# Two long attentions: key tiles in twos on TensorE, a third pair of score banks in the last chunk, and half of a copy on ScalarE

**Trace summary.** One profiled execution on the slowest core, in us unless ns is written; L12 is line 12 of the kernel. 1 busy time (PEld: TensorE's weight loads), 2 busy tenths in 40 slices (PEclk: granted clock), 3 DMA queues, 4 the chain that ended last, 5 costly groups with the idle time before them and its releaser, 6 DMA issues.

```text
span 556.2 us, 12269 instructions
## 1 busy us (share of the span) xinstructions
PE 519.2 (93%) x4974; PEld 322.0 (58%) x4974; DVE 376.7 (68%) x911; ACT 295.5 (53%) x373; POOL 116.1 (21%) x201
## 2 busy tenths in 40 slices
PE   8989999999978999998999999999798899999888
PEld 3845566568724555654555478745574355556566
DVE  6864462785786889757659998365567967883253
ACT  2777887234565766861527881221223647668411
POOL 3212120107688849102000200001000000000000
PEclk9999999999999999999999999999999899999999
DMA  7645648078240000000135930009902500000000
GB/s 193 176 125 151 175 119 366 2 217 203 59 138 2 2 2 2 2 3 2 67 125 232 377 143 1 1 34 280 224 4 85 255 1 3 2 1 2 3 0 4
DMA packets 18411, 52.60 MB, mean 95 GB/s; under 512 B 4345, under 2 KB 13418, under 8 KB 17386
## 3 DMA queue, kind: packets, MB, share of 16 engines
q1 hardware_dynamic: 17940, 50.91, 29.5%
q0 software_dynamic: 416, 0.92, 0.6%
HBM read 34.99 MB, written 14.71 MB: 89 GB/s over the span
## 4 chain that ended last, share of the span: by engine, by line
PE 60%; DVE 26%; ACT 4%; issue 4%; POOL 3%; SPq 1%; DMA 0%; DVEq 0%; ACTq 0%; POOLq 0%
PE psum L1487 10%; PE psum L1473 9%; PE psum L1462 4%; PE psum L864 4%; PE psum L2001 3%; PE psum L873 3%; PE psum L324 2%; PE psum L3276 2%; PE psum L3251 2%; PE psum L542 2%; PE psum L2028 2%; POOL rstd L266 2%; DVE experts L3443 2%; ACT ring L980 2%; DVE wide L3477 2%
## 5 line engine op out<-in xcount | busy, mean ns | idle before, releaser
L324 PE MATMUL psum<-ones 128*128 128x512 f32 (+3 forms) x196 | 75.0, 495 | 0.3 <-ACT experts L1224 0.3
L266 POOL TENSOR_TENSOR rstd<-rstd,minus_half 64x1 f32<-64x1 f32 x20 | 11.2, 558 | 291.8 <-DVE rstd L274 291.8
L1590 ACT ACTIVATE ring<-psum,l3x_gain_columns 128x1024 f32<-128x1024 f32 x49 | 54.4, 1114 | 22.5 <-PE psum L1473 22.4
L1590 ACT ACTIVATE ring<-psum,l1x_gain_columns 128x1024 f32<-128x1024 f32 x49 | 54.4, 1114 | 21.5 <-PE psum L1473 21.4
L1487 PE MATMUL psum<-ring,values 128*32 128x128 f32 x1568 | 62.7, 279 | 0.4 <-ACT ring L1590 0.4
L980 ACT ACTIVATE ring<-psum,l0x_key_scale 128x1024 f32<-128x1024 f32 x49 | 52.2, 1114 | 5.7 <-PE psum L864 5.7
L1487 PEld LDWEIGHTS psum<-ring,values 128*32 128x32 f32 x1568 | 37.0, 109 | 28.1 <-issue 24.0
L324 PEld LDWEIGHTS psum<-ones 128*128 128x128 f32 x196 | 33.2, 189 | 27.2 <-issue 24.5
L1699 DVE TENSOR_REDUCE l3x_tops<-psum 128x1 f32<-128x448 f32 x64 | 36.9, 619 | 9.2 <-PE psum L1462 9.1
L1699 DVE TENSOR_REDUCE l1x_tops<-psum 128x1 f32<-128x448 f32 x64 | 36.8, 619 | 9.2 <-PE psum L1462 9.1
L864 PE MATMUL psum<-l0x_Q_stack,wide 96*128 96x256 f16 x196 | 28.7, 273 | 2.1 <-ACT ring L980 2.1
(11 more groups left out here) (747 smaller groups left out, 977.2 us busy)
## 6 DMA issues: line engine op xcount, KB each, us to landing
wide<-keys_aside SPq DMA_DIRECT2D x54, 224.0 KB, 3.8
experts<-in_experts SPq DMA_DIRECT2D x1, 4608.0 KB, 13.9
experts<-in_experts SPq DMA_DIRECT2D x1, 4096.0 KB, 15.1
keys_aside<-experts SPq DMA_DIRECT2D x7, 448.0 KB, 2.8
ring<-in_ctx_tiles SPq DMA_DIRECT2D x1, 2352.0 KB, 10.8
scores_aside<-wide SPq DMA_DIRECT2D x2, 1120.0 KB, 4.4
experts<-in_experts SPq DMA_DIRECT2D x1, 2048.0 KB, 9.2
ctx_t<-in_ctx_t SPq DMA_DIRECT2D x3, 672.0 KB, 7.8
```

The lines of the kernel that those rows point to most:

```text
L266: nc.gpsimd.tensor_tensor(out, base, exponent, ALU.pow).then_inc(*mem.pool_done.mark(event))
L324: mem.nc.tensor.matmul(mem.psum[:, bank, 0:n * 128], mem.ones[:, :], spread(mem.ones[:, :], 1, [128, n, 128]), start=True, stop=True)
L1590: nc.scalar.activation(probs[:, t % PROBS, :].rearrange("p (b n) -> p b n", b=2), ps[:, pair:pair + 2, :], ACT.Exp, scale=exp_gain[:, :]). ...
```

**Timings so far.**

| what | value |
|---|---|
| measured time, median of 3 runs | 558.53 us (557.59 to 559.23) |
| profiled execution, its span | 556.2 us |
| TensorE (PE) busy | 519.2 us, 93% |
| VectorE (DVE) busy | 376.7 us, 68% |
| ScalarE (ACT) busy | 295.5 us, 53% |
| GpSimd (POOL) busy | 116.1 us, 21% |
| chain that ended last, by engine | PE 60%, DVE 26%, ACT 4% |
| the same chain, by line | `weigh` L1487 10%, `scores` L1473 9%, `later_scores` L1462 4% |
| exponentials of the second cross attention (L1590) | 49 of 1114 ns, 54.4 us busy, 21.5 us idle ahead of them, waiting for PE |
| exponentials of the fourth cross attention (L1590) | 49 of 1114 ns, 54.4 us busy, 22.5 us idle ahead of them, waiting for PE |
| granted TensorE clock | 1.00 throughout both attentions |

**Task.**

```python
# x: (1, 64, 128), context: (1, 6272, 96), 16 heads of 8
q = x @ Wq.T + bq
k = context @ Wk.T + bk
v = context @ Wv.T + bv
attn = jnp.einsum('bihd,bjhd->bhij', q, k) * SCALE
attn = jax.nn.softmax(attn, axis=-1)
out = jnp.einsum('bhij,bjhd->bihd', attn, v)
out = out.reshape(B, NQ, IN_DIM)
return out @ Wo.T + bo
...
x = x + _L1_xattn_ref(_layernorm(x, axis=-1), ctx_768, ...)
...
x = x + _L3_xattn_ref(_layernorm(x, axis=-1), ctx_768, ...)   # the same mathematics, other weights
```

**Patch.** TensorE now takes the tiles of a chunk in twos: the scores of two tiles, with units between and around them by a fixed table, and then both `weigh`. In the last chunk (tiles 35 to 48) scores rotate through three bank pairs, the third made of two single banks that no unit needs any more, and the product that turns the rescaling factors always uses the remaining single bank. The factors are turned at the group of tiles 39 and 40 instead of at tile 38. ScalarE copies the second half of each turned maximum, with an instruction of its own ahead of its exponentials (before exponential 0, 20 and 34); VectorE keeps the first half. Two semaphores are merged into one.

```diff
@@ -80,6 +80,9 @@
 ASIDE_SENDS = 5
 EARLY_UNITS = {1: "KKK" "K" "VKVVK" "VKV" "KK" "KV", 3: "VV" "V" "V" "VVV" "V" "V" "VV" "V"}
 MAX_SUPERS = [3, 2, 2]
+UNITS_AROUND = {0: (3, 1, 1), 1: (1, 2, 2), 2: (0, 2, 2), 3: (0, 2, 2), 4: (0, 2, 2), 5: (0, 2, 2), 6: (0, 2, 1),
+                7: (0, 2, 1), 9: (0, 1, 3), 10: (0, 3, 0), 11: (1, 2, 2), 12: (1, 2, 2), 13: (1, 2, 2),
+                14: (1, 2, 2), 15: (1, 2, 2)}
 BIAS_ROW = 4096.0
...
@@ -1261,12 +1264,19 @@
         halves = range(2 * starts[k] // TPS, 2 * ends[k] // TPS)
         later.append([(next(numbers), n, at, g, s) for at, n in enumerate(halves) for g in range(G) for s in range(2)])
 
-    beside = {t: [] for t in range(KT_TILES)}
-    for k in range(1, N_CHUNKS):
-        since, until = 0 if k == 1 else ends[k - 2] - 4, ends[k - 1] - 5
-        for i, unit in enumerate(later[k]):
-            beside[since + i * (until - since) // len(later[k])].append((k, *unit))
-    after_save = {k: next(unit for unit in beside[ends[k - 2]])[1] for k in range(2, N_CHUNKS)}
+    groups = [list(range(t, min(t + 2, ends[k]))) for k in range(N_CHUNKS) for t in range(starts[k], ends[k], 2)]
+    group_of = {t: i for i, group in enumerate(groups) for t in group}
+    around = [UNITS_AROUND.get(i, (0, 0, 0)) for i in range(len(groups))]
+    turns = {group_of[ends[k - 1] - 4]: k for k in range(1, N_CHUNKS)}
+    assert sum(map(sum, around)) == sum(map(len, later))
+    first_beside = {group_of[ends[k - 2]]: k for k in range(2, N_CHUNKS)}
+    after_save = {k: sum(map(sum, around[:i])) for i, k in first_beside.items()}
+    THIRD_BANK = 5
+    score_banks = [2 * (t % RING) for t in range(starts[-1])]
+    last_ring = [THIRD_BANK] + score_banks[-2:]
+    score_banks += [last_ring[(t - starts[-1]) % 3] for t in range(starts[-1], KT_TILES)]
+    last_user = [max([m for m in range(t) if score_banks[m] == score_banks[t]], default=None) for t in range(KT_TILES)]
+    FACTORS_BANK = 7
 
     ready = early.supers_of_values
     late_keys = list(range(LATE, HALVES))
@@ -1288,11 +1298,13 @@
     first_scores, first_taken, first_copied, first_folded = (
         sem("first_scores"), sem("first_taken"), sem("first_copied"), sem("first_folded"))
     slot_scores, slot_read = sem("slot_scores"), sem("slot_read")
-    top_ready, top_turned, q_ready = sem("top_ready"), sem("top_turned"), sem("q_ready")
-    factors_turned, scaled, tree = sem("factors_turned"), sem("scaled"), sem("tree")
+    top_ready, top_turned = sem("top_ready"), sem("top_turned")
+    q_ready = [sem("q_ready_by_dve"), sem("q_ready_by_act")]
+    turn_slots = [[2 * k + sum(map(len, later[:k + 1])) + b for b in range(2)] for k in range(N_CHUNKS)]
...
+    factors_turned, tree = sem("factors_turned"), sem("tree")
     STEPS = 5
-    scores_ready, probs_ready, pv_done, o_saved = (
-        sem("scores_ready"), sem("probs_ready"), sem("pv_done"), sem("o_saved"))
+    scores_ready, probs_ready, pv_done, saved_then_scaled = (
+        sem("scores_ready"), sem("probs_ready"), sem("pv_done"), sem("saved_then_scaled"))
...
                     for b in range(2):
-                        bank = slot((q_ready, 2 * k + b + 1))
+                        bank = slot((q_ready[b], k + 1))
                         for j in range(4):
                             last = nc.tensor.matmul(ps[:, bank, j * 128:(j + 1) * 128], turn[:, 4 * b + j, :],
                                                     ident16[:, :], start=True, stop=True)
@@ -1448,10 +1460,11 @@
 
                     pe.wait_ge(*dve_done.at("factor_rows"))
                     for c in range(N_CHUNKS - 1):
-                        bank = slot((scaled, c + 1))
+                        if c:
+                            pe.wait_ge(saved_then_scaled, N_CHUNKS - 1 + c)
                         for b in range(2):
                             last = nc.tensor.matmul(
-                                ps[:, bank, b * 128:(b + 1) * 128],
+                                ps[:, FACTORS_BANK, b * 128:(b + 1) * 128],
                                 factor_rows[:, c, 4 * b:4 * b + 4, :].rearrange("p i r -> p (i r)"), ident,
                                 start=True, stop=True)
                         last.then_inc(factors_turned, 1)
@@ -1464,11 +1477,12 @@
                                      start=True, stop=True).then_inc(slot_scores, 1)
 
...
+                    u, j, pair, k = t // TPS, t % TPS, score_banks[t], chunk_of[t]
                     pe.wait_ge(*stacked_with(u))
-                    pe.wait_ge(q_ready, 2 * k + 2)
-                    if t >= RING:
-                        pe.wait_ge(probs_ready, t - RING + 1)
+                    for by_one in q_ready:
+                        pe.wait_ge(by_one, k + 1)
+                    if last_user[t] is not None:
+                        pe.wait_ge(probs_ready, last_user[t] + 1)
                     for g in range(G):
                         last = nc.tensor.matmul(ps[:, pair + g // 2, (g % 2) * 256:(g % 2 + 1) * 256],
                                                 stack[0:STACK, u, g, j * 128:(j + 1) * 128],
@@ -1479,7 +1493,7 @@
                     k = chunk_of[t]
                     if t == starts[k]:
                         if k:
-                            pe.wait_ge(o_saved, k)
...
@@ -1505,20 +1519,21 @@
                 fill(mem, pe, 512, 0)
                 scores(0)
                 scores(1)
-                for t in range(KT_TILES):
-                    k = chunk_of[t]
-                    if t == 0:
-                        for _, *unit in beside[t]:
+                units = iter([unit for of_chunk in later for unit in of_chunk])
+                for i, group in enumerate(groups):
+                    for unit in islice(units, around[i][0]):
+                        later_scores(*unit)
+                    for t, count_after in zip(group, around[i][1:]):
+                        if t + RING < KT_TILES:
+                            scores(t + RING)
+                        for unit in islice(units, count_after):
                             later_scores(*unit)
-                    if t + RING < KT_TILES:
-                        scores(t + RING)
-                    if k + 1 < N_CHUNKS and t == ends[k] - 4:
-                        turn_top(k + 1)
-                    if k + 1 == N_CHUNKS and t == starts[k] + 3:
+                    if i in turns:
+                        turn_top(turns[i])
+                    if group[0] == starts[-1] + 4:
                         turn_factors()
-                    for _, *unit in beside[t] if t else []:
-                        later_scores(*unit)
-                    weigh(t)
+                    for t in group:
+                        weigh(t)
...
+                def second_half_of_top(k):
+
+                    act.wait_ge(top_turned, 2 * k + 2)
+                    bank = SLOTS[turn_slots[k][1] % len(SLOTS)]
+                    nc.scalar.activation(Q_stack[96:98, k, 2:4, :].rearrange("p g n -> p (g n)"), ps[96:98, bank, :],
+                                         ACT.Identity).then_inc(q_ready[1], 1)
+
+                second_half_of_top(0)
                 for t in range(KT_TILES):
+                    for k in range(1, N_CHUNKS):
+                        if t == ends[k - 1] - 1:
+                            second_half_of_top(k)
                     if N_CHUNKS > 1 and t == starts[-1] + 2:
                         act.wait_ge(*dve_done.at("below"))
                         nc.scalar.activation(factors[:, :, :], below[:, :, :], ACT.Exp, scale=exp_gain[:, :])\
                             .then_inc(*act_done.mark("factors"))
-                    pair = 2 * (t % RING)
+                    pair = score_banks[t]
...
@@ -1597,7 +1623,7 @@
                 if level == 1:
                     mem.state_kernel.pool_kernel(pool, [
                         (stacked, 16 * PER_STACK), act_done.at("Q_stack"), dve_done.at("Q_stack")],
-                        (q_ready, 4), dve_done.at("factor_rows"))
+                        (q_ready[0], 2), dve_done.at("factor_rows"))
...
-                    for b in range(2):
-                        dve.wait_ge(top_turned, 2 * k + b + 1)
-                        bank = SLOTS[next(slots) % len(SLOTS)]
-                        v.tensor_copy(Q_stack[96:98, k, :, :].rearrange("p g n -> p (g n)")[:, 512 * b:512 * b + 512],
-                                      ps[96:98, bank, :]).then_inc(q_ready, 1)
+                    dve.wait_ge(top_turned, 2 * k + 1)
+                    bank = SLOTS[next(slots) % len(SLOTS)]
+                    assert bank == SLOTS[turn_slots[k][0] % len(SLOTS)]
+                    v.tensor_copy(Q_stack[96:98, k, 0:2, :].rearrange("p g n -> p (g n)"), ps[96:98, bank, :])\
+                        .then_inc(q_ready[0], 1)
+                    next(slots)
 
                 def save(k):
 
                     dve.wait_ge(pv_done, ends[k])
-                    v.tensor_copy(saved[:, k, :], ps[:, O_BANK, 0:4 * T]).then_inc(o_saved, 1)
```

(31 more changed lines are left out.)

**After the run.** The kernel now needs 1.0% less time.

The changed kernel took 553.79 us (median of 4 runs, 551.84 to 561.45), the kernel before 558.42 us (median of 4, 557.59 to 559.23). The ratio is 0.9899, with a 95% interval of 0.9882 to 0.9916: about 1% faster, 4.7 to 6.6 us. The ratio leaves out the one disturbed execution of 561.45 us, whose granted clock was 0.975.

A forecast was written before the change was run, and what follows sets the result against it. The prediction took TensorE to set the pace in tiles with units and ScalarE without. Its terms, 3.8 + 1.6 + 0.8 - 1.9 = 4.3 us per attention, 8.6 us in both, gave 549.9 us, between 545.5 and 554.5 us.

The forecast's parts named there:

- The sum was 8.6 us: Both attentions together: 4.3 us saved in each, 8.6 us in both, with no later stage waiting for anything else.
- A passage is worth 0.27 us a pair: Tiles with units: removing every second TensorE passage around `weigh` saves 0.27 us a pair, 3.8 us an attention over fourteen pairs.
- Without units ScalarE sets 1.12 us a tile: Last chunk, tiles without units: eight exponentials in 8.93 us set the pace; saved TensorE work counts only where ScalarE waits.
- The third bank pair closes a gap of 0.8 us: Last chunk, factors turned: a third bank pair should close ScalarE's 0.90 us wait, saving 0.8 us an attention.
- the 0.90 us in which ScalarE waited while the factors were turned: Last chunk, turning of factors: ScalarE's idle time in the kernel before, expected to close for 0.8 us an attention.
- Sharing the copy: Turned maxima: sharing VectorE's copies frees about 1 us at the turned maximum and 0.6 us ahead of tile 0, per attention.
- 1.9 us taken off: Each attention: deduction of 1.9 us for three copies on ScalarE and VectorE nearly full in groups of five units.
- the prediction's 4.3 us: Each attention: the net saving forecast, 3.8 + 1.6 + 0.8 - 1.9 = 4.3 us.
- The prediction's counter-case: Seven groups of five units each 0.2 us slower, plus 2 us of ScalarE copies, no gains: 564 us; slower given chance 0.03.

**Why the prediction was right, and where its terms were not.**

The main cause is the one that the prediction named: TensorE sets the pace of both attention loops of the kernel before, every passage between `weigh` and the products of the other kind costs it time, and taking the tiles in twos halves the passages. With everything else of the change kept and only the twos undone, the kernel took 558.99 us, ratio to the kernel before 1.0007 (0.9984 to 1.0030), where the full change has 0.9899 (0.9882 to 0.9916); by the traces of the two loops, 5.6 of the 6.05 us went with the twos. The cause was right; where the gain would fall, and how much of it, was mostly not.

In the rows, weight loads of scores stand 0.20 us behind a `weigh`, and those of a `weigh` 0.20 to 0.37 us behind scores or units. `weigh` loads tiles of 32 columns in f32, scores and units tiles of 128 in f16. The factor products load 128 columns in f32, and directly behind scores no idle time stands ahead of them, so the type alone does not make the gap. The Trainium skill, in "TensorEngine Tiling (Array Packing)", section "Key Properties", says: "Changing tiling mode (not just tile) drains the TensorE". The traces fit that, with 0.25 us for a passage to and fro; no run changed the tile width alone.

The time, predicted as 549.9 us in a range of 545.5 to 554.5, came out at 553.79 us. The sum was 8.6 us; the two traces show 6.05 us, 2.34 in the second and 3.71 in the fourth attention. Its terms, one by one:

- **A passage is worth 0.27 us a pair, 3.8 us an attention, on fourteen pairs with units.** The size of one passage was nearly right, but only about a third of the 3.8 us came. Two tiles with four units went from 3.00 to 2.83 us. With VectorE's reductions halved the pair took 2.75 us, so the passage itself gives 0.25 us; the other 0.08 us goes to the three single banks, which VectorE empties more slowly than TensorE fills them within a pair (the last unit of a pair stood 0.26 us). Tiles 2 to 16 took 1.48 us less, but four of their units had moved ahead of them, and tiles 21 to 31 took 0.31 us less with one unit more. A further unit costs a pair 0.19 us (3.02 - 2.83), so for equal work I estimate gains of 0.7 and 0.5 us. Part of the rest was lost ahead of the turned maxima, where TensorE now stands 0.33 and 0.60 us instead of 0.19 and 0.18 us.
- **Without units ScalarE sets 1.12 us a tile, so nothing is gained there.** This step was wrong, and it hid a gain. Eight exponentials in 8.93 us looked like ScalarE at its limit, because one exponential lasts 1.114 us. But TensorE's cycle for one tile, 0.58 us of `weigh` with its passage and 0.54 us of scores with theirs, is 1.12 us as well, and each exponential was released by it. With two tiles at a time and three bank pairs the tiles come every 0.995 us, and six exponentials take 6.13 us: the first 1.12, each further one 1.00. That brought 0.8 us over tiles 31 to 37 in each attention, and from tile 39 to the end another 0.8 us: 1.25 us, less about 0.44 us (0.77 - 0.33) for the scores of one tile that the changed kernel has already done by then. At this pace TensorE (1.99 us a pair) and ScalarE (1.00 us an exponential) are level, and no run shows which of them would stop a further gain.
- **The third bank pair closes a gap of 0.8 us.** Right in sign, but for another reason and with a cost that I missed. With two pairs and the factors free of waits, a pair of tiles took 2.23 us again and tiles 29 to 48 took 21.29 us, against 19.85 us with three pairs: 1.44 us an attention. Neither part helps alone: with the third pair but single tiles the pace stayed at 1.12 us a tile.
- **The same term again, the 0.90 us in which ScalarE waited while the factors were turned.** The gap grew, to 2.32 us in the second attention. The third pair takes two of the three single banks, so both factor products go through one, and the second waits until VectorE has scaled with the first. The pairs around it lie 4.55 us apart in the second attention and 3.74 in the fourth; with both products in one bank and a single wait they lie 2.89 us apart, and the kernel took 549.80 us. So the wait cost 1.66 + 0.85 = 2.5 us by the traces. The diff showed it: the change adds a wait of TensorE on `saved_then_scaled` between the two products. I read the bank's new name and did not price the wait. In the second attention it is longer because VectorE has 3.72 us of other work ahead of its scaling.
- **Sharing the copy gives 0.6 us ahead of tile 0 and 1 us at the second maximum.** Far too much. With both halves on VectorE again the kernel took 553.45 us, not to be told from 553.79 us, and by its trace the sharing is worth 0.03 us in the second attention and 0.59 us in the fourth. At the second maximum it costs about 0.25 us, as ScalarE's copy stands behind two exponentials. The stretch around that maximum still became 1.18 us shorter, about 1.0 us for equal work, which the term would have had right by luck: in the kernel before, units had stood 0.69 and 0.51 us there for VectorE's copies, and the new table has no units beside those two tiles. Of two more runs with the new table, one with both copies on VectorE and one with the twos undone, the same stretch took 8.32 us (one unit fewer in it than before the change) and 8.26 us (three fewer), where it had been 9.76. That points to the table; no run changed it alone. At the start of the second attention, ScalarE had loaded the exponential's table 6 us early, in a stretch in which it had nothing to do; the new copy stands between the last other work and the exponentials, the load of 1.28 us moved behind it, and exponential 0 starts when the load ends (176.36 us) although its scores are under way from 175.19 us. The Trainium skill, in "ScalarE: Activation LUTs", section "What ACT_TABLE_LOAD costs", gives about 1283 ns for the load alone, and the trace agrees with 1.28 us.
- **1.9 us taken off for ScalarE's copies and a full VectorE.** No run measures this term by itself; it stood in for the losses above.

Put together by these estimates, each attention gained 1.2 us beside units, 1.0 us at the second maximum, 0.8 us in tiles 31 to 37 and 0.8 us behind tile 39, the fourth 0.5 us more at its start, and the factor turning took back 1.42 and 0.62 us: 2.4 and 3.7 us, against 2.34 and 3.71 us in the traces. That the prediction's 4.3 us came near is partly luck: passages and the copy were put too high, the unit-free tiles and the factor wait at nothing or with the wrong sign.

The prediction's counter-case, pairs of five units slower than before, did not come: 3.02 us against 1.50 + 1.69 = 3.19 us. Its 564 us does not come out of its own terms either: 7 x 0.2 + 2 us in each attention would give 565.3 us, and the 2 us counted once for both 563.3 us.

**What to carry over.**

Before calling an engine the limit because its instructions lie end to end, add up the cycle of the engine that feeds it: here both gave 1.12 us, and the feeder was the limit. When a change gives buffers to one use, look for the use that lost them, and price each new wait in the diff by what the awaited engine does at that time. Before putting a copy on ScalarE ahead of the first exponential, see where the table load will go.

**What was not expected of the hardware.**

Exponentials that are released one by one by TensorE take 1.116 us each (five in 5.58 us); queued ones, their scores ready before the one ahead has ended, add 1.00 us each (six in 6.13 us). The Trainium skill, "ScalarE: Activation LUTs", section "What ACT_TABLE_LOAD costs", says that back-to-back ACTIVATEs overlap by about 93 ns; the traces show 0.11 to 0.12 us for these, a little more. The prediction took the single duration as the pace and so put ScalarE's floor at least 0.11 us a tile too high. The trace of the kernel before already had the shorter pace, where two scores were ready ahead of the loop:

```profile
176.13 2.12 ACT L1590 ACTIVATE ring<-psum,l1x_gain_columns 128x1024 f32<-128x1024 f32 x2 [6.23 <-PE psum L1473]
```

Two exponentials in 2.12 us are 1.12 and 1.00.
